# The first group's W2 pass held to the end and joined with the last token's

## The edit

The rounded pieces of group 0 go to a tile of their own, `held`. Their W2 matmuls are issued as group 32, after group 31; the last token's hidden values are written into column 0 of `held`, and `last_mm` goes. Statistics, scaling and store of group 0 move with it (`fin_end`: halves of 512 columns, the residual added on VectorE, four stores). The residual rows `x2r` have one buffer in place of two, with a load issued behind the store of the group ahead.

```diff
+    held = sb("held", 32 * 128, BF16)
-    x2r = [sb("x2r%d" % k, D, F32) for k in range(2)]
+    x2r = sb("x2r", D, F32)
...
         def quant_rnd(m):
-            v_q[m] = V(lambda e: e.tensor_scalar(piece(m), piece(m), RC, -RC, OP.add, OP.add),
+            dst = held3[:, 4 * m:4 * m + 4, :] if m < 8 else piece(m)
+            v_q[m] = V(lambda e: e.tensor_scalar(dst, piece(m), RC, -RC, OP.add, OP.add),
                        q_tok[m])
         def w2_mm(m):
-            q.wait("t", v_q[m], *(v_w2q[4 * j:4 * j + 4] if m < 8 else ()),
-                   a_fa[Gx - 2] if Gx >= 2 and j == 0 else None)
+            q.wait("t", v_q[m] if Gx < NG else v_hxq[0],
+                   *(v_w2q[4 * j:4 * j + 4] if Gx == 1 else ()),
+                   a_fa[Gx - 2] if Gx >= 3 and j == 0 else None)
             for c in range(4 * j, 4 * j + 4):
+                hid = (held3[:, c, :] if Gx == NG else
+                       h43[:, ring(32 * f + c), 128 * g:128 * (g + 1)])
...
+        def fin_end():
+            Gx, k = NG, NG % 2
+            pb, Y, X2 = pairW2[k], yev[k], x2r
+            toks = []
+            for n in range(2):
+                h = slice(512 * n, 512 * (n + 1))
+                toks.append(A(lambda e, h=h: e.activation(
+                    Y[:, h], pb[:, h], AF.Identity, bias=sc("bF", k), scale=sc("rF", k)),
+                    *d_out[Gx - 2], g_fc[Gx]))
+            for n in range(2):
+                h = slice(512 * n, 512 * (n + 1))
+                t = V(lambda e, h=h: e.tensor_tensor(Y[:, h], Y[:, h], X2[:, h], OP.add),
+                      *x2_ld[Gx], toks[n])
+                for i, (p0, p1, r0) in enumerate(rows(Gx)):
+                    q.dma("sy", out_h[r0:r0 + p1 - p0, h], Y[p0:p1, h], "oe%d" % (2 * n + i), t)
...
-            v_hxq[0] = V(lambda e: e.tensor_scalar(hxq[:, :], X0, -RC, None, OP.add), t2)
-        def last_mm():
...
+            v_hxq[0] = V(lambda e: e.tensor_scalar(held3[:, :, 0], X0, -RC, None, OP.add), t2, v_q[7])
...
-            if 0 <= m < NW:
+            if 8 <= m < NW + 8:
                 w2_mm(m)
-            if m == NW:
-                last_mm()
...
-                load_x2((m - 11) // 8 + 2)
+                load_x2((m - 11) // 8 + 1)
...
         fin_stats(NG)
         fin_chain(NG)
-        fin_apply(NG)
-        fin_store(NG)
+        fin_end()
```

More of the change, by code:

```diff
@@ L169, in build_program @@
     hx = sb("hx", 64, F32)
-    hxq = sb("hxq", 32, BF16)
+    held = sb("held", 32 * 128, BF16)
     yev = [sb("yev%d" % k, D, F32) for k in range(2)]
-    x2r = [sb("x2r%d" % k, D, F32) for k in range(2)]
+    x2r = sb("x2r", D, F32)
     b_end = place[0]
@@ L187, in build_program @@
         hs4 = hs.ap().rearrange("p (f c t) -> p f c t", f=2, c=32)
+        held3 = held.ap().rearrange("p (c t) -> p c t", c=32)
         h43 = h4.ap().rearrange("p (c t) -> p c t", c=NH4)
@@ L677, in build_program @@
         g_re, g_sv = Z(NW // 4), Z(NW // 4)
-        v_q, p_w2 = Z(NW), Z(NW)
+        v_q, p_w2 = Z(NW), Z(NW + 8)
         v_bc2, v_amax, v_g2 = Z(NF + 1), Z(NF + 1), Z(NF + 1)
@@ L822, in w2_mm @@
             pb = pairW2[Gx % 2]
-            q.wait("t", v_q[m], *(v_w2q[4 * j:4 * j + 4] if m < 8 else ()),
-                   a_fa[Gx - 2] if Gx >= 2 and j == 0 else None)
+            q.wait("t", v_q[m] if Gx < NG else v_hxq[0],
+                   *(v_w2q[4 * j:4 * j + 4] if Gx == 1 else ()),
+                   a_fa[Gx - 2] if Gx >= 3 and j == 0 else None)
             for c in range(4 * j, 4 * j + 4):
+                hid = (held3[:, c, :] if Gx == NG else
+                       h43[:, ring(32 * f + c), 128 * g:128 * (g + 1)])
                 for jj in range(2):
-                    p_w2[m] = P(lambda e, c=c, jj=jj: e.matmul(
-                        pb[:, 512 * jj:512 * (jj + 1)],
-                        h43[:, ring(32 * f + c), 128 * g:128 * (g + 1)],
+                    p_w2[m] = P(lambda e, c=c, jj=jj, hid=hid: e.matmul(
+                        pb[:, 512 * jj:512 * (jj + 1)], hid,
                         w2q[:, D * c + 512 * jj:D * c + 512 * (jj + 1)],
@@ L833, in rows @@
         def rows(Gx):
-            if Gx == 0:
-                return 1, 128, 0
             if Gx == NG:
-                return 0, 1, T_TOK - 1
-            return 0, 128, 128 * Gx - 1
+                return [(0, 1, T_TOK - 1), (1, 128, 0)]
+            return [(0, 128, 128 * Gx - 1)]
         def load_x2(Gx):
@@ L843, in load_x2 @@
                 return
[L844 to L847, removed]
+            x2_ld[Gx] = [q.dma("sy", x2r[p0:p1, 0:D], x2_h[r0:r0 + p1 - p0, :],
+                               "x2l%d" % k, g_fo[Gx - 1] if Gx >= 2 else fin_ready[0])
+                         for k, (p0, p1, r0) in enumerate(rows(Gx))]
         def fin_stats(Gx):
-            np_ = 1 if Gx == NG else 128
             pb = pairW2[Gx % 2]
[L852 to L861, removed]
+            raw, mv = cols("bnF", 0, 12), cols("mF", 0, 2)
+            V(lambda e: e.bn_stats(raw[:, 0:6], pb[:, 0:512]), v_fs[Gx - 1], p_w2[8 * Gx + 7])
+            t = V(lambda e: e.bn_stats(raw[:, 6:12], pb[:, 512:1024]))
+            v_fs[Gx] = V(lambda e: e.bn_aggr(mv, raw), t, g_fc[Gx - 1])
         def fin_chain(Gx):
-            np_ = 1 if Gx == NG else 128
             f, g, k = Gx // 4, Gx % 4, Gx % 2
[L866 to L872, removed]
+            g2 = sc("g2x") if Gx == NG else cols4("g2", f)[:, g:g + 1]
+            mF, vF = cols("mF", 0, 2)[:, 0:1], cols("mF", 0, 2)[:, 1:2]
+            eF, rs, rF, bF = [sc(n, k) for n in ("eF", "rsF", "rF", "bF")]
+            old = a_fa[Gx - 2] if Gx >= 3 else None
             t = G(lambda e: e.tensor_scalar(eF, vF, g2, g2, OP.mult, OP.mult), v_fs[Gx],
@@ L875, in fin_chain @@
             t = G(lambda e: e.tensor_scalar(eF, eF, EPS, None, OP.add), t)
-            t = G(lambda e: e.tensor_tensor(rs, eF, nhalf[0:np_, :], OP.pow), t)
+            t = G(lambda e: e.tensor_tensor(rs, eF, nhalf, OP.pow), t)
             t = G(lambda e: e.tensor_scalar(rF, rs, g2, None, OP.mult), t)
-            g_fc[Gx] = G(lambda e: e.tensor_scalar(bF, mF, rF, none1[0:np_, :], OP.mult, OP.mult), t)
+            g_fc[Gx] = G(lambda e: e.tensor_scalar(bF, mF, rF, none1, OP.mult, OP.mult), t)
@@ L880, in fin_apply @@
         def fin_apply(Gx):
-            np_ = 1 if Gx == NG else 128
             k = Gx % 2
-            pb, Y, X2 = pairW2[Gx % 2], yev[Gx % 2], x2r[Gx % 2]
+            pb, Y, X2 = pairW2[Gx % 2], yev[Gx % 2], x2r
             a_fa[Gx] = A(lambda e: e.activation(
[L885 to L889, removed]
@@ L891, in fin_store @@
-        def fin_store(Gx):
[L892 to L897, removed]
+                Y[:, :], pb, AF.Identity, bias=sc("bF", k), scale=sc("rF", k)),
+                *(d_out[Gx - 2] if Gx >= 3 else [fin_ready[0]]), g_fc[Gx])
+            g_fo[Gx] = G(lambda e: e.tensor_tensor(Y[:, :], Y[:, :], X2[:, 0:D], OP.add),
+                         *x2_ld[Gx], a_fa[Gx])
@@ new lines, in fin_store @@
+        def fin_store(Gx):
+            d_out[Gx] = [q.dma("sy", out_h[r0:r0 + p1 - p0, :], yev[Gx % 2][p0:p1, :],
+                               "ot%d" % (Gx % 2), g_fo[Gx]) for p0, p1, r0 in rows(Gx)]
+        def fin_end():
[13 more added lines that the diff above has]
+                    q.dma("sy", out_h[r0:r0 + p1 - p0, h], Y[p0:p1, h], "oe%d" % (2 * n + i), t)
@@ L899, in last_hidden, with hold_scale @@
+        v_lastg, v_hxq = [None], [None]
+        def hold_scale():
+            v_lastg[0] = V(lambda e: e.tensor_copy(sc("g2x"), cols4("g2", 0)[:, 0:1]), v_g2[0])
         def last_hidden():
@@ L916, in last_hidden @@
             v_lastg[0] = V(lambda e: e.tensor_scalar(g1, m1, wcons[0:1, 2:3], 1.0 / 127.0,
-                                                     OP.mult, OP.mult))
+                                                     OP.mult, OP.mult), v_lastg[0])
             t2 = V(lambda e: e.tensor_scalar(s1, i1, 127.0, None, OP.mult), t2)
@@ L922, in last_hidden @@
             t2 = V(lambda e: e.tensor_scalar(X0, X0, mc, RC, OP.mult, OP.add), t2)
-            v_hxq[0] = V(lambda e: e.tensor_scalar(hxq[:, :], X0, -RC, None, OP.add), t2)
-        def last_mm():
[L926 to L935, removed]
+            v_hxq[0] = V(lambda e: e.tensor_scalar(held3[:, :, 0], X0, -RC, None, OP.add), t2, v_q[7])
+        fin_ready = [None]
         load_x2q(4)
@@ L1004, in build_program @@
                 scales(f1 - 1)
+                if f1 == 1:
+                    hold_scale()
             next(work, None)
@@ L1007, in build_program @@
                 q.wait("v", v_w2q[31], *kw_free)
-            if n == 0:
-                v_x2z[0] = V(lambda e: e.memset(x2r[0][0:1, :], 0.0))
             if n == 32:
-                for Gx in range(2):
-                    load_x2(Gx)
+                load_x2(1)
             if n < NW and n % 4 == 3:
                 save(n // 4)
-            if m >= 8 and m % 8 == 0 and m // 8 - 1 < NG:
+            if m >= 16 and m % 8 == 0 and m // 8 - 1 < NG:
```

(6 more changed lines are left out.)

## The program it belongs to

```python
def act_quant(x):                      # per token, 8 bits
    scale = 127.0 / jnp.clip(jnp.max(jnp.abs(x), axis=-1, keepdims=True), 1e-05)
    return jnp.clip(jnp.round(x * scale), -128, 127) / scale
def bit_linear(x, w):                  # w: ternary, one scale
    ...
def ffn(x, w1, conv_w, conv_b, w2):    # w1: 4096 x 1024, w2: 1024 x 4096
    h = bit_linear(x, w1)
    h = depthwise_conv1d(h, conv_w, conv_b)   # 3 taps along the tokens
    h = silu(h)
    return bit_linear(h, w2)
x = x + layernorm(recurrence(layernorm(x)))
x = x + layernorm(ffn(layernorm(x)))
```

## The kernel as it stood

| what | us |
|---|---|
| median of 3 runs | 1347.68 (1346.52 to 1349.06) |
| profiled execution, its own time | 1346.05 |
| its span, slowest core | 1344.5 (cores 1341.0 to 1344.5) |
| TensorE busy in the span | 1169.9 (87%) |
| VectorE busy in the span | 1108.0 (82%) |
| ScalarE, GpSimd busy | 859.8, 415.5 |
| TensorE clock granted, mean of this core | 0.944 |

### Its profile

The page is one execution under the profiler, slowest core; times in us unless marked ns, Lnnn a source line. Parts: engine busy times, 40 slices in busy tenths (PEclk is TensorE's granted clock), DMA queues, the critical chain, the costliest instruction groups (busy, mean ns, idle before and its releaser), DMA issues.

```text
span 1344.5 us, 18673 instructions; the slowest of 8 cores (1341.0 to 1344.5 us)
## 1 busy us (share of the span) xinstructions
PE 1169.9 (87%) x6184; PEld 602.6 (45%) x6184; DVE 1108.0 (82%) x2302; ACT 859.8 (64%) x1133; POOL 415.5 (31%) x652
## 2 busy tenths in 40 slices
PE   0455798997467799999999999999999999999897
PEld 0344576775122344444444444444444444444342
DVE  1257699996599999999999999999999999888761
ACT  1776799998599766666666666666665666555101
POOL 1122222321277113323224322243322342212233
PEclk9987788888699999999999999999999999999899
DMA  9994389995663101212111211111211111101120
GB/s 205 328 320 142 105 244 288 309 324 184 210 193 127 47 33 48 66 60 63 48 48 48 73 54 63 48 48 47 78 51 61 49 32 48 48 32 32 48 79 32
DMA packets 40099, 146.51 MB, mean 109 GB/s; under 512 B 4804, under 2 KB 4804, under 8 KB 39748
## 3 DMA queue, kind: packets, MB, share of 16 engines
q1 hardware_dynamic: 39572, 142.69, 33.7%
q0 software_dynamic: 432, 2.62, 1.2%
HBM read 114.36 MB, written 33.55 MB: 110 GB/s over the span
## 4 chain that ended last, share of the span: by engine, by line
PE 68%; DVE 18%; DMA 6%; ACT 4%; issue 2%; POOL 1%; SPq 1%; POOLq 0%; DVEq 0%; ACTq 0%
PE pF L827 31%; PE pO L700 27%; PE pF L323 4%; DMA stg<-w1T 4%; PE pO L369 2%; DVE h L737 2%; DVE xs L390 2%; DMA xs<-x 2%; DVE hsc L353 1%; DVE h L742 1%; PE pF L930 1%; PE pT L444 1%; DVE ysb L358 1%; DVE sm L377 1%; DVE sm L379 1%
## 5 line engine op out<-in xcount | busy, mean ns | idle before, releaser
L700 PE MATMUL pO<-xqT,w1q 128*128 128x512 bf16 x2048 | 488.9, 383 | 36.9 <-ACT hp L706 27.7
L827 PE MATMUL pF<-w2q,h 128*128 128x512 fp8e4 x2048 | 479.8, 380 | 1.8 <-DVE h L816 1.8
L700 PEld LDWEIGHTS pO<-xqT,w1q 128*128 128x128 fp8e4 x2048 | 198.8, 98 | 283.0 <-issue 58.2
L827 PEld LDWEIGHTS pF<-w2q,h 128*128 128x128 bf16 x2048 | 200.4, 98 | 241.6 <-issue 4.6
L706 ACT ACTIVATE hp<-pO 128x512 bf16<-128x512 f32 x256 | 152.5, 596 | 231.2 <-PE pO L700 229.8
L737 DVE SCALAR_TENSOR_TENSOR h<-hp,cwt,h 128x512 bf16<-128x512 bf16 x256 | 204.1, 797 | 0.7
L723 ACT ACTIVATE bt<-hp,cwt 128x512 bf16<-128x512 bf16 x256 | 184.6, 721 | 6.4 <-ACT hp L706 0.4
L749 ACT ACTIVATE h<-h 128x1024 bf16<-128x1024 bf16 x128 | 135.1, 1055 | 75.3 <-DVE h L742 74.9
L810 DVE TENSOR_TENSOR h<-h,bc 128x512 bf16<-128x512 bf16 x256 | 150.9, 589 | 0.0
L873 POOL TENSOR_SCALAR sm<-sm 128x1 f32<-128x1 f32 (+1 forms) x33 | 17.2, 522 | 376.5 <-DVE sm L860 376.5
L742 DVE TENSOR_TENSOR h<-h,bt 128x512 bf16<-128x512 bf16 x256 | 116.6, 455 | 15.5 <-ACT bt L723 2.1
(11 more groups left out here) (144 smaller groups left out, 1440.6 us busy)
## 6 DMA issues: line engine op xcount, KB each, us to landing
stg<-w1T SPq DMA_DIRECT2D x40, 512.0 KB, 13.2
xs<-x SPq DMA_DIRECT2D x32, 512.0 KB, 11.3
stg<-w2T SPq DMA_DIRECT2D x32, 512.0 KB, 8.4
x2c<-xs SPq DMA_DIRECT2D x32, 512.0 KB, 8.2
stgC<-w2T SPq DMA_DIRECT2D x32, 512.0 KB, 5.0
x2r<-x2c SPq DMA_DIRECT2D x31, 512.0 KB, 5.1
out<-yev SPq DMA_DIRECT2D x31, 512.0 KB, 3.7
x2q<-x2c SPq DMA_DIRECT2D x28, 512.0 KB, 3.4
```

Of the source, the lines that this page charges most:

```text
L700: p_w1[n] = P(lambda e, k=k: e.matmul(bankW1[n % 2], w1q[:, HD * k + 128 * c:HD * k + 128 * (c + 1)], xT[:, :, k, :], start=(k == 0), stop ...
L827: p_w2[m] = P(lambda e, c=c, jj=jj: e.matmul(pb[:, 512 * jj:512 * (jj + 1)], h43[:, ring(32 * f + c), 128 * g:128 * (g + 1)], w2q[:, D * c ...
```

## Measured

New time over old: 1.0216, so slower.

The changed kernel took 1376.14 us (median of 4 runs) against 1347.83 us before: a ratio of 1.0216, 95% interval 1.0199 to 1.0232, or 28.3 us more. The forecast was 1343.9 us.

The account below looks back on a forecast made before the run. TensorE was taken to bound the second stage, VectorE just ahead but setting the pace at its start. 4.0 us saved there, less about 0.2 us more in the closing chain, gave 3.8 us less: 1343.9 us, range 1341.3 to 1346.8.

Parts of the forecast that it names:

- The W2 pass that leaves the start: Start of second stage: without the first group's W2 matmuls, the second group's first W2 piece starts 4.0 us earlier, not 13.5.
- The end's matmuls: Closing pass: the held W2 matmuls stream the same columns as the last token's pass of 13.54 us, so nothing is saved.
- the way to the other side that was named: Absmax steps: VectorE falls behind, the gain goes, the large last store costs 1.5 us; about 1349 us, no separate chance.
- The addition: Closing chain: the GpSimd add of 2.33 us becomes two VectorE half adds of 0.7 us each, one behind the evacuation.
- The last store: End: store grows from one row to 128, in halves; whole ones took 3.7 us; closing chain together about 0.2 us more.
- The residual load: Before the closing addition: the prediction gave the last group's residual load no term and no size.

## Afterwards

### Why the prediction was wrong

The kernel became 28.3 us slower, where 3.8 us less had been forecast. **The main cause: the change moves the group of 127 rows from the start of the program, where its transfers had time, to the end, and a transfer of 127 rows runs at the pace of a single DMA engine.** Its residual load took 23.07 us and its stores 22.8 us, at 24 to 26 GB/s and a DMA share of 0.06 to 0.07. With the same rows moved as 112 and 15, and nothing else changed, the kernel took 1342.3 us against 1345.88 us for the kernel before beside it (ratio 0.9972, 0.9956 to 0.9988): 3.6 us less, close to what the forecast had expected of the change itself.

The Trainium skill (DMA: Bandwidth & Descriptors, "Why a DMA increments its semaphore by 16 and not by 1") states the rule: the number of engines is the largest one up to 16 that divides the slowest dimension on both sides of the transfer, here the rows, so 127 rows go to one engine and, worked out by it, 126 rows to 14. The traces agree with it: 127 rows held 0.06 to 0.07 of the DMA engines, and cutting off one row gave 1343.59 us (one run). The load of 127 rows landed in one step of its semaphore, that of 126 rows in 14 and that of a whole group in 16, as many steps as the rule gives engines.

**Step by step.**

- *The W2 pass that leaves the start brings about 4.0 us there, not the 13.5 us of a pass, since VectorE sets the pace then.* Right: 4.28 us from the first absmax transposes to the second group's first W2 piece, which waited for VectorE's rounding as foreseen, and 4.13 us at the beginning of the last pass.
- *The end's matmuls save nothing.* Right: 13.98 us for the held pass, 13.97 us for the old one. (The forecast's 13.54 us came from a view that began within the pass.)
- *VectorE without its lead may fall behind at the absmax steps (the way to the other side that was named).* It did not: 4.13 of the 4.28 us won at the start were still there at the last pass.
- *The addition costs two VectorE halves of about 0.7 us.* Right: 1.29 us for both.
- *The last store lands as whole groups do, in 3.7 us, so the closing chain costs about 0.2 us more.* This is the step that failed. 3.7 us was the median of stores of 128 rows; the store in question has 127 and one. It took 22.8 us from the last addition to the end of the span, against 3.9 us when cut into 112, 15 and 1 rows: 18.9 us. (The terms as the forecast wrote them, 0.7 and 3.7 us against 2.33 and 1.7 us, add up to 0.4 us rather than 0.2. With load and stores cut, the stretch from the last pass to the end took 10.0 us against 9.2 us before, 0.8 us more.)
- *The residual load was not in the sum at all.* This failed too: it was put at nothing without a reason, as if it landed in time. With 127 rows it was issued at 1326.97 and held the addition until 1350.47, 13.87 us behind the first evacuation's start, against 0.81 us with the rows cut: 13.1 us.

The sum from the traces: 18.9 and 13.1 us make 32.0 us. The times say the same, each taken against the kernel before beside it: the changed kernel was 28.3 us slower and the one with all rows cut 3.6 us faster, 31.9 us apart. Each part was also taken away alone. With the load early, in a buffer of its own, the kernel took 1360.7 us, 14.9 us more than the kernel before, so 13.4 us of the loss were gone; with only the stores cut it took 1356.0 us, 10.2 us more, so 18.2 us were gone. Together that is 31.6 us, the whole again within the noise. The single residual buffer is no cause by itself: with the rows cut, the load goes into the same buffer at the same place and lands in 4.8 us. A second buffer would have let the slow load be issued a group sooner and so might have hidden it; that was not run.

The kernel before already showed it. First come the issue row and the landing times of its `x2r`, then its view of the transfers from 440 to 475 us, then the stretches view (busy times, clock, DMA share, GB/s):

```profile
L72 SPq DMA_DIRECT2D x2r<-x2c x33: 320/375/9507, 445.5 to 1316.6; - x33
...
DMA to landing us min/median/max: 4.9/5.1/25.4
...
x2r<-x2c SPq DMA_DIRECT2D x1, 512.0 KB, 25.4
x2r<-x2c SPq DMA_DIRECT2D x1, 508.0 KB
...
458.00:470.00 12.00, 8.07 (x37) 3.91 (x38) 10.27 (x25) 7.95 (x12) 1.63 (x4) 0.86 0.06 26
```

Group 0's load of 127 rows (508 KB) was issued at about 445.5 us, and the views give it no landing time. The longest time in them, 25.4 us, belongs to the 128 rows issued right behind it, and from 458 to 470 us the DMA share was 0.06 at 26 GB/s, as at the end of the changed kernel. The last step of the 127-row load's own semaphore stands in the trace at 470.11 us, 24.6 us behind its issue, and that of group 0's store 22.3 us behind its own. The load was first used near 509.7 us: it had 64 us. The forecast read the median of a group of rows that did not hold the transfer in question. Part 6 of the page left the 508 KB transfers out, the full list has them without a landing time, and that gap was the sign to read further.

### What to carry to other kernels

When work moves to the end of a program, price every transfer that moves with it by its own shape, not by the median of its neighbours: what was hidden behind 64 us of other work is then paid in full. Before a transfer of 127 rows, or by the rule above of any count that no number from 2 to 16 divides, stands on the closing chain, cut it into parts whose row counts have a large one (112 and 15 here: 4.8 us in place of 23; 126 and 1 did as well). And read the longest landing time of a line, not only the median.

### What the runs showed of the hardware

A slow transfer also held up what was issued behind it on the same queue. In the kernel before, the issue of the 128-row load right behind the 127-row load took 9.5 us (the 9507 ns in the row above), where the median of such an issue is 0.38 us, and this load landed only 25.4 us behind its issue (median 5.1 us): 15 of its 16 landing steps had come by 458.87 us, and the last one came at 471.35, just behind the 127-row load's. In the changed kernel one of the four last store issues took 3.96 us, and the first 0.23 us; with the rows cut, all six took 2.33 us together. What an issue waits for there was not tested. The two last stores of 127 half-rows were issued 4.4 us apart, but landed one behind the other, at 1364.11 and 1374.35 us.
